# The output projection and the expert mixture as one stage, a sigmoid in one instruction, and fixed places in SBUF

## The diff under test

The output phase and the mixture phase become one, `tail_phase`. The scaling of the last pair's second half, with its way through DRAM, moves from attention into it. In it TensorE takes the first 8 tiles with the heads outside and the tiles inside, 7 of 8 pairs ahead of the scaled one; the gate, up and down weights are loaded and split in the same stage; the first 8 tiles finish their layer norm, the first chunk is turned and routed between the last tiles of the output product; the norm of the last 8 tiles goes over ScalarE (scale and shift by row), VectorE (gain) and GpSimd (addition to x). The tiles of SBUF are given fixed offsets. In the setup ScalarE computes the sigmoid, where it computed an exponential that VectorE turned into a sigmoid by an addition and a reciprocal.

```diff
@@ -240,8 +249,6 @@
                 ins = nc.vector.tensor_tensor(z[:, :, :], z[:, :, :], wide(rstd), ALU.mult)
                 ins.then_inc(z_ready, 1)
                 dve.wait_ge(exp_ready, k + 1)
-                link.then(nc.vector.tensor_scalar(e[:, :, :], e[:, :, :], 1.0, None, ALU.add))
-                link.then(nc.vector.reciprocal(e[:, :, :], e[:, :, :]))
                 nc.vector.tensor_tensor(z[:, :, :], z[:, :, :], e[:, :, :], ALU.mult).then_inc(h_ready, 1)
                 dve.wait_ge(h_ready, k + 1)
             dve.wait_ge(lg_ready, 1)
@@ -257,7 +264,7 @@
             n_moved = 0
             for k in range(2):
                 act.wait_ge(z_ready, k + 1)
-                nc.scalar.activation(e[:, :, :], z[:, :, :], ACT.Exp, scale=-1.0).then_inc(exp_ready, 1)
+                nc.scalar.activation(e[:, :, :], z[:, :, :], ACT.Sigmoid).then_inc(exp_ready, 1)
                 if k == 1:
                     act.wait_ge(y_ready, len(pairs))
                 for t in range(PT):
@@ -771,8 +778,7 @@
                     load_bias(c + 1, 1)
 
             pairs_loop(sp, body)
-            send_rows(PAIRS - 1, 1, False)
-            sp.wait_ge(rows_in, 16 * 2 * PAIRS)
+            sp.wait_ge(rows_in, 16 * (2 * PAIRS - 1))
             for s in bias_in:
                 sp.wait_ge(s, (16 if cosine else 64) * PAIRS)
 
@@ -908,7 +914,6 @@
                     nulls(c + 1, 1)
 
             pairs_loop(pool, body)
-            scale(PAIRS - 1, 1)
 
         @block.tensor
         def _(pe):
@@ -1155,110 +1160,34 @@
             move_reciprocals(dve, copy, t_ps[slot_of(len(last_plan))], PAIRS - 1, 1)
-def output_phase(nc, keep, big, l):
+def tail_phase(nc, a, keep, big, l, out, ahead, scratch):
     with ExitStack() as stack:
...
-def mixture_phase(nc, a, keep, l, out, ahead):
...
+        core = Core(nc, stack, f"moe{l}", 64 * KB)
         VALUES = EXPERTS + 1
         TURN = 3
...
+        HALF = TILES // 2
         shapes = {"gate": [P, KC, UNITS, EM], "up": [P, KC, UNITS, EM], "down": [EM, UNITS, DIM]}
         w = {n: core.sb(f"w_{n}", s) for n, s in shapes.items()}
+        wh = {n: core.sb(f"wh_{n}", s, F32R) for n, s in shapes.items()}
+        wl = {n: core.sb(f"wl_{n}", shapes[n], F32R) for n in ("gate", "up")}
+        iota = keep["iota"]
+        early, late = (lambda n, s, dt=F32: core.sb(f"{n}0", s, dt)), (lambda n, s, dt=F32: second.sb(f"{n}1", s, dt))
+        y = core.sb("y", [P, HALF, DIM])
+        second = Core(nc, stack, f"moe{l}", HEADS_AT)
+        wl["down"] = second.sb("wl_down", shapes["down"], F32R)
+        xs, xT, xh, xl = ([early(n, s, dt), late(n, s, dt)] for n, s, dt in (
+            ("xs", [P, CT, DIM], F32), ("xT", [P, KC, CHUNK], F32), ("xh", [P, KC, CHUNK], F32R), ("xl", [P, KC, CHUNK], F32R)))
+        low, leaky, hid, hid_h, hid_l = ([second.sb(f"{n}{j}", [P, CHUNK], dt) for j in range(2)] for n, dt in (
+            ("low", F32), ("leaky", F32), ("hid", F32), ("hid_h", F32R), ("hid_l", F32R)))
+        acc = second.sb("acc", [P, CT, DIM])
+        assert second.at <= 64 * KB
+        wt = core.sb("wt", [EXPERTS, DIM])
         wtT = core.sb("wtT", [P, KC, EXPERTS])
...
         lt = core.sb("lt", [P, CT, EXPERTS])
         red = core.sb("red", [P, CT])
         top = core.sb("top", [P, CT, 8])
@@ -1266,16 +1195,20 @@
         top_f = core.sb("top_f", [P, CT, 2])
         pick = [[core.sb(f"pick{j}{k}", [P, CT, EXPERTS]) for k in range(2)] for j in range(2)]
         wsum = core.sb("wsum", [P, CT])
-        low = [core.sb(f"low{j}", [P, CHUNK]) for j in range(2)]
-        leaky = [core.sb(f"leaky{j}", [P, CHUNK]) for j in range(2)]
-        hid = [core.sb(f"hid{j}", [P, CHUNK]) for j in range(2)]
-        hid_h = [core.sb(f"hid_h{j}", [P, CHUNK], F32R) for j in range(2)]
-        hid_l = [core.sb(f"hid_l{j}", [P, CHUNK], F32R) for j in range(2)]
-        acc = core.sb("acc", [P, CT, DIM])
+        nv_wide = core.sb("nv_wide", [P, P])
+        base = core.sb("base", [P, DIM])
+        st = core.sb("st", [P, TILES, 6])
+        mean, var, tmp, rstd = (core.sb(n, [P, TILES]) for n in ("mean", "var", "tmp", "rstd"))
+        assert core.at <= LATE_AT
         tp = core.ps("tp", [P, BANK])
-        lp = core.ps("lp", [P, CT, EXPERTS])
+        lp_bank = core.ps("lp", [P, BANK])
+        lp = lp_bank[:, 0:CT * EXPERTS].rearrange("p (i e) -> p i e", e=EXPERTS)
         gu = [[core.ps(f"{n}{j}", [P, BANK]) for n in ("gate", "up")] for j in range(2)]
         yp = core.ps("yp", [P, CT, DIM])
+        pair_of = lambda bank: (bank[:, 0:DIM], bank[:, DIM:BANK])
+        op = [x for bank in (tp, lp_bank, gu[0][0], gu[0][1]) for x in pair_of(bank)]
+        op += [bank for k in range(2) for bank in (gu[1][0][:, k * DIM:(k + 1) * DIM], gu[1][1][:, k * DIM:(k + 1) * DIM],
+                                                   yp[:, k, :], yp[:, 2 + k, :])]
         dve_did, staged, turned, moved, xl_ready, logits_ready, shift_ready, exp_ready = (
             core.sem(n) for n in ("dve_did", "staged", "turned", "moved", "xl_ready", "logits_ready",
                                   "shift_ready", "exp_ready"))
@@ -1283,8 +1216,15 @@
             core.sem(n) for n in ("gu_ready", "low_ready", "leaky_ready", "hid_ready", "hid_h_ready",
                                   "hid_l_ready", "y_ready", "y_read"))
         wt_moved, wh_ready, wl_ready = (core.sem(n) for n in ("wt_moved", "wh_ready", "wl_ready"))
+        rden_out, rows_in, scaled, base_ready, o_ready, o_read, normed, x_final = (
+            core.sem(n) for n in ("rden_out", "rows_in", "scaled", "base_ready", "o_ready", "o_read", "normed", "x_final"))
         if out is not None:
             x_ready, stored = core.sem("x_ready"), core.sem("stored")
+        wo, g_out, nv_col, rows = keep["output"]["wo"], keep["output"]["g_out"], keep["output"]["nv_col"], keep["rows"]
+        var_ready, rstd_ready = keep["var_ready"], keep["rstd_ready"].sem
+        norms = keep["rstd_ready"].expect(2) - 2
+        out_loaded = keep["output"]["loaded"]
+        link_did = keep["dve_did"]
         w_in = keep["loads"].sem
         block = core.block()
         loaded = keep["loads"].expect(16 * 9)
@@ -1302,6 +1242,10 @@
         @block.sync
         def _(sp):
             name = lambda n: a[f"L{l}_cond_{n}"]
+            sp.dma_start(scratch[1, :, :], keep["rden_t"][1][:, :]).then_inc(rden_out, 16)
+            sp.wait_ge(rden_out, 16)
+            src = bass.AP(tensor=scratch.tensor, offset=NQ * P, ap=[[SEQ, 2], [0, DH], [1, SEQ]])
+            sp.dma_start(rows[:, :], src).then_inc(rows_in, 16)
             sp.dma_start(wt[:, :], name("wt")).then_inc(w_in, 16)
             for n in ("gate", "up"):
                 sp.dma_start(w[n][:, :, 0:NS, :].rearrange("p k u m -> p k (u m)"),
@@ -1311,12 +1255,13 @@
             sp.dma_start(w["down"][:, 0:NS, :], name("sw_down").rearrange("(u m) d -> m u d", m=EM)).then_inc(w_in, 16)
             sp.dma_start(w["down"][:, NS:UNITS, :], name("w_down").rearrange("e m d -> m e d")).then_inc(w_in, 16)
             sp.wait_ge(w_in, loaded)
+            sp.wait_ge(o_ready, TILES)
             ahead(sp)
             if out is not None:
-                rows = out.rearrange("b (t p) d -> p (b t) d", p=P)
+                rows_out = out.rearrange("b (t p) d -> p (b t) d", p=P)
                 with sp.Fori(0, NCHUNK) as c:
                     sp.wait_ge(x_ready, c + 1)
-                    sp.dma_start(rows[:, bass.ds(c * CT, CT), :], keep["x"][:, bass.ds(c * CT, CT), :]).then_inc(stored, 16)
+                    sp.dma_start(rows_out[:, bass.ds(c * CT, CT), :], keep["x"][:, bass.ds(c * CT, CT), :]).then_inc(stored, 16)
                 sp.wait_ge(stored, 16 * NCHUNK)
 
         @block.gpsimd
@@ -1325,7 +1270,17 @@
                 pool.wait_ge(moved, c * KC + KC)
                 nc.gpsimd.tensor_tensor(xl[j][:, :, :], xT[j][:, :, :], xh[j][:, :, :].bitcast(F32), ALU.subtract).then_inc(xl_ready, 1)
 
-            chunks_loop(pool, split_x)
+            pool.wait_ge(rows_in, 16)
+            heads = big["q"][:, PAIRS - 1, :].rearrange("p (b k) -> p b k", b=BATCH)[:, :, 2 * P:6 * P]
+            nc.gpsimd.tensor_tensor(heads, heads, rows[:, :].rearrange("p (b k) -> p b k", b=BATCH), ALU.mult).then_inc(scaled, 1)
+            for k in range(2):
+                cut = slice(k * HALF, (k + 1) * HALF)
+                pool.wait_ge(var_ready, norms + k + 1)
+                nc.gpsimd.tensor_tensor(rstd[:, cut], var[:, cut], keep["minus_half"][:, cut], ALU.pow).then_inc(rstd_ready, 1)
+            split_x(0, 0, False)
+            pool.wait_ge(normed, 3)
+            nc.gpsimd.tensor_tensor(keep["x"][:, HALF:, :], keep["x"][:, HALF:, :], y[:, :, :], ALU.add).then_inc(x_final, 1)
+            chunks_loop(pool, lambda c, j, last: None if last else split_x(c + 1, 1 - j, last))
 
         @block.vector
         def _(dve):
@@ -1341,7 +1296,9 @@
                 did(ins)
                 dve.wait_ge(dve_did, c * LINKS + n[0])
 
```

(200 more changed lines are left out.)

91 lines of the change are left out of this document (removed).

## The program it belongs to

```python
def attention(x, bias):                     # layers 0 and 2; 16 heads of 64, one shared key and value
    q, k, v = project(layernorm(x))         # layer 2 normalises q and k to length 1
    p = softmax(q @ k.T + bias, causal and masked, with one null key)
    return layernorm((p @ v) @ Wo) * g_out  # this is added to x

# the bias of layer 2 is a table over relative positions:
h = silu(ln(pos @ w0 + b0) * g0)
h = silu(ln(h @ w1 + b1) * g1)
table = h @ w2 + b2

def mixture(x, g):                          # layers 1 and 3; 8 experts of width 128, 2 shared units
    scores = softmax((x @ wt.T + g @ wg.T) / 2)
    weights = top 2 of scores, divided by their sum
    y = sum of weights * ((leaky(x @ w_gate[e]) * (x @ w_up[e])) @ w_down[e])
    return y + (leaky(x @ sw_gate) * (x @ sw_up)) @ sw_down   # this is added to x
```

## Where the time went without the edit

| | |
|---|---|
| time, median of 3 runs | 2007.74 us (2003.44 to 2007.94) |
| time of the profiled execution | 2010.59 us |
| its span in the trace | 2008.8 us |
| TensorE busy | 1623.4 us (81%) |
| VectorE busy | 1207.8 us (60%) |
| ScalarE busy | 869.2 us (43%) |
| GpSimd busy | 460.8 us (23%) |
| mean granted TensorE clock | 0.924 of full speed |

### One profiled run, no edit

How to read it: one execution, slowest core, us unless ns; L and a number is a source line. 1 busy time by engine, 2 the same in 40 slices (tenths; PEclk the granted TensorE clock), 3 DMA queues, 4 the chain that set the end, 5 groups by cost and what they waited for, 6 DMA issues and landing times. The chain is left out here.

```text
span 2008.8 us, 36206 instructions
## 1 busy us (share of the span) xinstructions
PE 1623.4 (81%) x12252; PEld 1324.8 (66%) x12252; DVE 1207.8 (60%) x2737; ACT 869.2 (43%) x1911; POOL 460.8 (23%) x458
## 2 busy tenths in 40 slices
PE   0368699999999969399977649999999995938987
PEld 0234477877778758377754337878788774837776
DVE  6643466666666624577774526666666663457776
ACT  0112366666666620222223316666666763022222
POOL 1000523333333200100000054445344420010000
PEclk9679799999999979699998859999999997969999
DMA  2098223323233200300000011111111110020000
GB/s 85 0 99 90 95 84 110 91 88 92 86 110 89 86 22 0 105 1 1 1 1 0 0 37 48 43 49 38 53 50 42 53 56 22 1 79 11 1 11 22
DMA packets 53161, 97.95 MB, mean 49 GB/s; under 512 B 5826, under 2 KB 32082, under 8 KB 53076
## 3 DMA queue, kind: packets, MB, share of 16 engines
q1 hardware_dynamic: 53076, 96.84, 18.5%
HBM read 85.03 MB, written 11.80 MB: 48 GB/s over the span
## 5 line engine op out<-in xcount | busy, mean ns | idle before, releaser
L1117 DVE CUSTOM_DVE_ANT_0 attend_sim<-attend_s,attend_bias,attend_ns 128x384 f32<-128x384 f32 (+7 forms) x384 | 312.1, 813 | 259.3 <-PE attend_s L930 184.8
L1054 ACT ACTIVATE attend_sim<-attend_sim,attend_nmax 128x1024 f32<-128x1024 f32 (+7 forms) x512 | 395.4, 774 | 50.7 <-DVE attend_nmax L1117 42.3
L937 PE MATMUL attend_t<-keep_ident,attend_sim 128*128 128x128 f32 x2304 | 343.5, 276 | 27.2 <-ACT attend_sim L1054 23.8
L937 PEld LDWEIGHTS attend_t<-keep_ident,attend_sim 128*128 128x128 f32 x2304 | 267.7, 141 | 93.1 <-ACT attend_sim L1054 64.6
L1049 ACT ACTIVATE attend_pt<-attend_t 128x512 f32<-128x512 f32 (+3 forms) x384 | 187.8, 489 | 267.4 <-PE attend_t L937 265.6
L930 PE MATMUL attend_s<-layer_ka,attend_qa 128*128 128x512 f32 (+2 forms) x768 | 274.7, 412 | 35.2 <-DVE attend_nmax L1117 23.0
L971 PE MATMUL attend_o<-attend_pt,layer_v 128*64 128x128 f32 x4608 | 279.8, 275 | 7.5 <-DVE attend_pt L1095 5.8
L971 PEld LDWEIGHTS attend_o<-attend_pt,layer_v 128*64 128x64 f32 x4608 | 249.9, 137 | 30.4 <-issue 30.4
L930 PE MATMUL attend_s<-layer_kb,attend_qb 128*128 128x512 f32 (+2 forms) x768 | 227.5, 351 | 0.0
L1095 DVE COPY attend_pt<-attend_t 128x512 f32<-128x512 f32 (+3 forms) x384 | 211.5, 551 | 4.1 <-PE attend_t L937 3.0
L930 PEld LDWEIGHTS attend_s<-layer_ka,attend_qa 128*128 128x128 f32 x768 | 126.2, 191 | 78.5 <-DVE attend_nmax L1117 42.5
(11 more groups left out here) (205 smaller groups left out, 2468.1 us busy)
## 6 DMA issues: line engine op xcount, KB each, us to landing
attend_rows<-scratch SPq DMA_DIRECT2D x32, 512.0 KB
bias_table<-early_table SPq DMA_DIRECT2D x1, 9216.0 KB, 95.6
attend_bias<-in_fside_16xSxS SPq DMA_DIRECT2D x8, 1024.0 KB, 6.3
keep_square<-bias_table SPq DMA_DIRECT2D x8, 1024.0 KB, 5.0
attend_bias<-in_fside_16xSxS SPq DMA_DIRECT2D x8, 896.0 KB, 4.8
attend_bias<-in_fside_16xSxS SPq DMA_DIRECT2D x8, 768.0 KB, 6.0
attend_bias<-bias_table SPq DMA_DIRECT2D x8, 768.0 KB, 4.3
attend_bias<-in_fside_16xSxS SPq DMA_DIRECT2D x8, 640.0 KB, 4.2
```

The costliest lines, as they stand in the source:

```text
L937: last = nc.tensor.transpose(t_ps[slot_of(g)][:, u * P:(u + 1) * P], sim[m % RING][:, (first + u) * P:(first + u + 1) * P], ident[:, :])
L1054: nc.scalar.activation(sim[m % RING][:, 0:width], sim[m % RING][:, 0:width], ACT.Exp, bias=nmax[:, t:t + 1], scale=-1.0, accum_out=rsum[:, ...
L1117: nc.vector.tensor_tensor_reduce(sim[m % RING][:, 0:width], s_ps[short][:, 0:width], tile, -1.0, ns0[:, t:t + 1], ALU.add, ALU.min, nmax[: ...
```

## Forecast, written ahead of the run

The prediction took single uncovered chains of work in the setup and between attention and mixture as the bound. Its sum was 2007.7 - 28.4 + 1 - 67 = about 1914 us, range 1900 to 1930.

## Measured

New time over old: 0.9611, so faster.

The changed kernel takes 1928.71 us (median of 4 runs, 1925.14 to 1931.31) where the kernel before takes 2007.64 (4 runs beside it). The ratio is 0.9611, 95% interval 0.96 to 0.9623: 79 us less.

A forecast was written before the change was run, and what follows sets the result against it.

The forecast's parts named there:

- The setup: Setup, two position-network layers: VectorE's addition and reciprocal go, 2 x 14.2 = 28.4 us, less about 1 us for a table switch.
- The scaled pair and the weights: Between attention and mixture: last pair scaled by about 741, under output products ending near 756; weight loads no longer waited for.
- TensorE would stall some 7 us for tile 12: Output products, each of two layers: tile 12 waits for its place until about 777, so TensorE loses some 7 us.
- the first hidden work: Start of the mixture: first hidden work near 812 instead of 845, 33 us for each of two layers, 67 together.
- VectorE's terms up to the release of tile 12: 8 tiles at about 0.8 us, statistics 1.5, four passes of 2.29, a copy, two weight splits of 2.82: about 777.
- ScalarE's eight tiles: Behind the router's products, before the first hidden work: ScalarE scales eight tiles in 3 us.
- TensorE would be one unit ahead: Start of the mixture: TensorE is one unit ahead by then, worth perhaps a microsecond.
- VectorE's gathers of the output tiles: Risk outside the sum: gathers colliding with GpSimd, or one more exposed wait in each layer, would cost some 5 to 15 us.
- Fixed places could slow the attention loops: Attention loops, some 1400 us: new fixed SBUF places slow them 8%, 110 us, ending at 2024 us; slower had chance 0.03.

## Review

### Why the prediction was right, and where it missed

The prediction said 1914 us, from 1900 to 1930, and the time was 1928.7: 79 us gained of 94, and 1.3 us inside the upper end of the range.

**The main cause of the outcome.** 30 us come from the setup, where ScalarE's sigmoid replaces VectorE's reciprocal of 12.95 us and an addition of 1.23, twice; the kernel before with this alone took 1977.7 us instead of 2007.8. 61 us come from the two stretches between attention and mixture, 121.5 us each before and 91.2 after, because two waits now lie under TensorE's output products: that for the last pair of heads, whose softmax reciprocals go through DRAM before GpSimd scales it, and that for the expert weights to be loaded and rounded. With TensorE made to wait for that pair again, the changed kernel took 1960.1 us, 31 more; with the expert weights asked for as late as before it took 1962.1 us, 33 more. The mixtures give 8 us back. The profiled attention and projection phases came out 3 us longer in sum.

**The setup, 27.4 us forecast (28.4 less 1 for a table load).** Right, and a little small: 30.1 us in the trace. The gaps between the instructions went too, ScalarE's first pass began 1.2 us sooner in that execution, and the second table load (1.28 us) fell into a stretch where nothing waited for ScalarE.

**The scaled pair and the weights would be hidden under the output products.** Right. The pair was scaled by 714.2 us, when TensorE still had 10 us of its other heads to do; the rounding of the weights began 20 us before VectorE's first split.

**TensorE would stall some 7 us for tile 12 of the 16 output tiles, and the first hidden work would come 88 us after the end of attention.** The stall came as said, 7.29 us, but partly by luck. VectorE's terms up to the release of tile 12, as the forecast lists them, add up to 23.4 us behind the first half of the output products, and so to 55.6 us after the end of attention, not to the 53.2 that it states; it came to 53.4 because VectorE began 2.3 us before TensorE had ended that half. From there to the end of the output products 21 us were forecast and 20.5 measured: tile 12 ran at half the clock, 5.66 us and not 3.62, and the turning of the chunk and the router's products took less than was allowed for them. Behind them 14 us were forecast and 17.3 measured, and these are the 3 us by which the stretch was missed (91.2 us and not 88, so each of the two gains was 30.3 us and not 33). Two terms were sized too small. GpSimd's split of x fell beside VectorE's routing, where a sum of 128x4 then took 2.31 us; with the split moved into an idle time of VectorE it took 0.14, and the stretches fell to 88.7 and 88.9 us. ScalarE's eight tiles took 4.05 us and not 3.

**TensorE would be one unit ahead when the mixture begins, worth about a microsecond.** This is the step that failed. It was ahead, and so it idled: 8.4 us, and the granted clock was 0.63 of full speed in the 10 us from 790 on. And GpSimd's addition of the second half to x, which the change had put off the chain, blocked VectorE's subtraction beside it for 2.3 us. The mixtures did not gain, they lost 5.2 and 3.0 us: the third of the first ten units of each came 4.4 us later behind the first than it did before. With the addition left out (the last 8 tiles of x then lack it) the third unit came 2.7 and 3.0 us sooner again; with idle products that kept TensorE busy in its pause, 2.2 and 2.3 us sooner. As a whole the mixtures took 4.9 and 2.4 us less without the addition, and 4.3 and 4.0 less with the idle products. Most of the difference is the clock at the changes of chunks further on, where a step takes about 1.5 us more when the clock falls. That is chance as far as these runs show: the same mixture with the same slow start had the slow step at the first change of chunks in one execution and the fast one in another.

**VectorE's gathers of the output tiles could collide with GpSimd, or one more wait be exposed, for 5 to 15 us.** The forecast named this and left it outside its sum. The price was about right, the place was not: no gather ran beside GpSimd, each took 0.41 or 0.42 us, and what GpSimd blocked was the routing's sum (2.2 us in each layer) and the subtraction of hidden values (2.3). With the half clock at the mixture's start (2.2), which the forecast did not name, that is about 13 us for two layers, against a miss of 15.

**Fixed places could slow the attention loops (the way to be slower).** This did not happen. The forecast put some 1400 us into the attention loops; they hold 990, so that 8% of them would have been 79 us and not 110. The attention of layer 2 took 492.7 us after 492.2; that of layer 0 took 497.9 before, 500.6 in this execution and 496.4 to 498.3 in five others.

### What to carry to other kernels

Where two stages meet, look for waits that no instruction's data needs yet: here a product over 8 pairs waited for the last pair alone, and a load waited for the start of its stage. Put back alone, each cost 16 to 19 us a layer, and each showed before the change as idle time of the large engines at once: from 724 to 740 us and from 820 to 830 TensorE and VectorE did nothing, and ScalarE 0.4 us of work. Work moved off the chain onto GpSimd is not free where an instruction of VectorE with two operands in SBUF runs beside it (2.2 and 2.3 us were lost here); look at what will run beside it, not only at whether GpSimd has time. An engine that gets ahead by the change may pause: TensorE's pause of 8.4 us was paid again in clock, 2.2 us a layer, and belongs in the sum.

### What the runs showed of the hardware

GpSimd blocked VectorE by whole instructions, and how long had nothing to do with the size of the blocked one. A sum of 128x4 that takes 0.14 us took 2.31 us when it came 0.06 us behind the start of a GpSimd subtraction of 2.36 us; a subtraction of 128x512 took 3.00 instead of 0.69 and ended 0.55 us after the GpSimd addition did. A VectorE product with one input in PSUM kept its time beside the same addition (0.69 us). The Trainium skill ("SBUF — State Buffer", Who interferes with whom) says that a VectorE instruction with two inputs in SBUF contends with a GpSimd instruction that reads SBUF, and that the ports they share are an exclusive lock. Both long instructions agree with it. GpSimd's power of 128x8 does not: it reads SBUF and took 3.62 us by the record, and VectorE's passes of 128x2048 with two inputs in SBUF kept their 2.28 and 2.29 us beside it, in the changed kernel and in all five kernels made from it. Whether that power holds the ports only for a part of its recorded time was not tried.

TensorE's clock fell after short pauses as well, but not each time. In the changed kernel it had a mean of 0.66 of full speed in the 4 us behind a pause of 1.9 us at a change of chunks, and the full clock at the same place, behind the same pause, in the kernel with idle products at the mixture's start. In layer 3 a pause of 2.11 us at that place was followed by the half clock in the changed kernel (first product 0.58 us) and by the full one (0.39 us) where only the weights' load had been put back. What decides between the two clocks at such a place was not found.

With 7.5 us of products that nobody reads, put into the pause of 8.4 us at the start of each mixture, the third unit came 2.2 and 2.3 us sooner. The whole kernel was about 0.5% faster (ratio 0.9563 against 0.9611, some 9.6 us), of which these 4.5 us are the part that is shown to come from them.
